# A two-layer encoder with soft and hard mixtures of experts on one core: reordered combine turns, spare products, halved outputs of the large experts

### What does this kernel compute?

```python
h = embed(x, mask)                                    # gather of rows, layer norm
h = h + attention0(layernorm(h))                      # one head, causal
h = h + soft_moe(layernorm(h))                        # 64 experts of 16 slots, hidden 384, gelu
h = h + attention1(layernorm(h))                      # 12 heads of 16, rotary
h = h + switch_moe(layernorm(h))                      # 8 experts of 512 rows, hidden 768, gelu (tanh)

# soft_moe: D = softmax(logits over tokens), C = softmax(logits over slots)
Xs = einsum('bmd,bmnp->bnpd', x, D); Y = einsum('bsd,bms->bmd', expert(layernorm(Xs)), C)
# switch_moe: each token goes to the expert of its largest router logit, up to 511 of them per expert;
# the expert's gelu'd output is scaled by the router's probability
```

### Which lines change?

In the combine stage VectorE's `less_max`, `choose` and `place` move from the end of a turn to the start (the last two by one turn), and the split of `x4` comes ahead of the normed rows `x5`; ScalarE copies `x4hi` before `exp_combine`. TensorE gets spare products of a constant operand (`keep_busy`) in the tower's first slots and at the ends and starts of stages. The large experts' second product, bias, gelu, gate and scatter go in two halves; both of their first weights are split, and the first two row loads issued, inside the combine stage. An extra ScalarE instruction applies each expert stage's function ahead of its first use. In the tower the third group's gathers come earlier, the loads and the split of `phi` later, and the slot stage has three buffers.

```diff
+def keep_busy(pe, T, out, n):
+    for _ in range(n):
+        pe.matmul(out, T["spare"][:, 0:P], T["spare"][:], start=True, stop=True)   # 128x128 by 128x512, F32R
 # tower, sync and gpsimd
+                sp.wait_ge(gathered[0], 16 * GB)
                 sp.dma_start(T["phiT0"][:], ins["phiT"][0:P]).then_inc(phi_in, 16)
...
+                        if e == 0:
+                            gather(2, 2 * (s // 3))
+                            gather(2, 2 * (s // 3) + 1)
...
-                    if s >= 4 and e is not None and e + 2 < NG:
+                    if s >= 4 and e is not None and 2 < e + 2 < NG:
                         gather(e + 2, s - 4)
 # tower, vector
-                    if e == 1 and s in (1, 2):
-                        phi_normed(s - 1)
                     if e == 1 and s in (4, 5):
-                        phi_lo(s - 4)
+                        phi_normed(s - 4)
+                    if e == 2 and s in (1, 2):
+                        phi_lo(s - 1)
 # tower, tensor
+                keep_busy(pe, T, idle_bank, 14)
                 pe.wait_ge(qk_in, 64)
...
                         ).then_inc(qk_product, 1)
+                keep_busy(pe, T, idle_bank, 48)
...
                 def slot(s, e, a, x, n0, n1, n2, f):
+                    if (a == 0 and s != 1) or (a == 1 and s >= 5):
+                        keep_busy(pe, T, idle_bank, 6 if a == 0 and s == 5 else 3)
...
                 each_slot(slot)
+                keep_busy(pe, T, b7, 14)
 # experts, tensor
+                keep_busy(pe, T, idle_bank, 20)
                 turn_rows(0, 0)
+                keep_busy(pe, T, idle_bank, 4)
                 turn_rows(1, 1)
+                keep_busy(pe, T, idle_bank, 0 if routed else 10)
                 each_pair(pe, turn)
+                if not routed:
+                    keep_busy(pe, T, hbank(0, 0), 20)
...
-                        last.then_inc(w2_done, 1)
+                            if (j + 1) % (4 // halves) == 0:      # halves = 2 for the large experts, else 1
+                                last.then_inc(w2_done, 1)
 # experts, scalar
+                act.activation(hf[:, 0, 0:1], T["half"][:, 0:1], act_fn)
                 act.wait_ge(small_in, 16 * (1 if ln is None else 7))
 # large experts, gpsimd
-                            wait_apart(pool, gated, n + 1)
                             for j in range(4):
+                                if j % 2 == 0:
+                                    wait_apart(pool, gated, 2 * n + j // 2 + 1)
 # combine, sync
                 each_turn(turn)
+                for k in range(3):
+                    sp.wait_ge(scattered[k], 32 * ((NPAIR + 2 - k) // 3))
+                for u in range(2):
+                    large.load_rows(sp, u, u)
 # combine, tensor
+                    if t >= NB + 2:
+                        keep_busy(pe, T, bank[:, 3, :], 6)
                     if y is not None:
                         if y == 0:
+                            keep_busy(pe, T, bank[:, 6, :], 18)
...
+                    if t < 2:
+                        keep_busy(pe, T, bank[:, 6, :], 10)
...
+                        if t >= NB:
+                            keep_busy(pe, T, bank[:, 3, :], 4)
 # combine, scalar
+                    if y is not None:
+                        act.wait_ge(S["x4T_done"], y + 1)
+                        past(act, S["v_done"], y)
+                        act.activation(x4hi[:], x4T, ACT.Copy).then_inc(S["x4_hi_ready"], 1)
                     if n is not None:
                         exp_combine(n)
-                    if y is not None:
-                        act.wait_ge(S["x4T_done"], y + 1)
-                        past(act, S["v_done"], y)
-                        act.activation(x4hi[:], x4T, ACT.Copy).then_inc(S["x4_hi_ready"], 1)
...
-                    if t == NB + 4:
-                        act.wait_ge(large.w1_in[0], 48)
-                        act.activation(large.w1hi0[:], large.w1raw[0][:], ACT.Copy).then_inc(large.w1_hi_ready, 1)
+                    if t >= NB + 4:
+                        k = t - NB - 4
+                        act.wait_ge(large.w1_in[k], 48)
+                        act.activation(large.w1hi[k][:], large.w1raw[k][:], ACT.Copy).then_inc(large.w1_hi_ready, 1)
 # combine, vector: after the head maxima
+                    if w is not None:
+                        place(w)
+                    if z is not None:
+                        choose(z)
                     if p is not None:
...
                         dve.tensor_tensor(oT[:], head_out, einvT[:], ALU.mult).then_inc(S["o_ready"], 1)
+                    if n is not None:
+                        less_max(n)
                     if y is not None:
...
                     if r is not None:
                         read_logits(r)
-                    if n is not None:
-                        less_max(n)
-                    if z is not None:
-                        place(z)
-                    if r is not None:
-                        choose(r)
-                    if p is not None:                 # x5
...
                     if y is not None:                 # x4lo, x4both
...
+                    if p is not None:                 # x5
...
```

More of the change, by code:

```diff
@@ L120, in tower_program @@
         T["minus_upper"] = al.sb("minus_upper", [P, 1])
+        T["spare"], T["spare_set"] = al.sb("spare_operand", [P, 4 * P], F32R), al.sem("spare_operand_set")
         T["bank"] = ctx.enter_context(nc.psum_tensor("bank", [P, 8, 512], F32))
@@ L181, in __init__ @@
         else:
-            self.w1hi0, self.w1lo0 = sb("w1hi0", [P, 2, hid], F32R), sb("w1lo0", [P, 2, hid], F32R)
+            self.slots = [sb(f"slot_outputs_then_w1_part{k}", [P, NC * (D + 1)]) for k in range(2)]
+            parts = [w[:, 0:2 * hid].bitcast(F32R).rearrange("p (k h) -> p k h", k=2) for w in self.slots]
+            self.w1hi = [sb("w1hi0", [P, 2, hid], F32R), parts[0]]
+            self.w1lo = [sb("w1lo0", [P, 2, hid], F32R), parts[1]]
+            self.rows = [sb(f"rows{u}", [P, 4, D + DR]) for u in range(2)]
     def load_sums(self, sp, n, u):
@@ L186, in load_sums, with load_rows @@
                      ).then_inc(self.rows_in[u], 16)
+    def load_rows(self, sp, n, u):
+        x = self.src[ds(n * 4 * P, 4 * P), :].rearrange("(p j) d -> p j d", j=4)
+        sp.dma_start(self.rows[u][:, :, 0:D], x[:, :, TAG:]).then_inc(self.rows_in[u], 16)
+        sp.dma_start(self.rows[u][:, :, D:], x[:, :, TAG + P:TAG + D]).then_inc(self.rows_in[u], 16)
     def load_w1(self, sp, n, u):
@@ L322, in tower_phase @@
         nmc = sb("column_neg_max", [P, 2, GB])
-        stage = sb("slot_stage", [P, 2, GB, 1 + D])
+        stage = sb("slot_stage", [P, 3, GB, 1 + D])
         logits, col_max, exped = sem("logits"), sem("col_max"), sem("exped")
@@ L326, in tower_phase @@
         sums_done, stage_ready = sem("slots_summed"), sem("stage_ready")
-        stored = [sem("stored0"), sem("stored1")]
+        stored = [sem(f"stored{k}") for k in range(3)]
         kept, run_max = sb("kept_logits", [P, 3, GB, P]), sb("running_max", [P, 2, GB * P])
@@ L394, in slot @@
                         sp.dma_start(T["xs"][c * P:(c + 1) * P, g * GB:(g + 1) * GB, :],
-                                     stage[:, n2 % 2, :, :]).then_inc(stored[n2 % 2], 16)
+                                     stage[:, n2 % 3, :, :]).then_inc(stored[n2 % 3], 16)
                     if n0 is not None:
@@ L401, in slot @@
                     if n0 == (NG - 1) * NC + 3:
-                        sp.wait_ge(stored[0], 16 * ((NG - 1) * NC // 2 + 1))
+                        for g in range(NG - 3, NG):
+                            sp.wait_ge(stored[g * NC % 3], 16 * (g * NC // 3 + 1))
                         for u in range(2):
@@ L412, in _ @@
                 each_slot(slot)
-                for k in range(2):
-                    sp.wait_ge(stored[k], 16 * NG * NC // 2)
+                for k in range(3):
+                    sp.wait_ge(stored[k], 16 * ((NG * NC + 2 - k) // 3))
                 sp.wait_ge(T["xm_filled"], 16 * NE1 * CAP // (4 * P))
@@ L431, in slot @@
                         rsqrt(xvar, x + 1, xrs[:], xve[:], xrstd)
[L432 to L435, removed]
+                    if s in (0, 3) and e is not None:
+                        rsqrt(evar, 2 * e + 1 + s // 3, rs[:], ve[:], erstd)
+                        if e == 0:
+                            gather(2, 2 * (s // 3))
+                            gather(2, 2 * (s // 3) + 1)
                     if s == 4 and e == 0:
@@ L629, in _ @@
                 st.link(dve.memset(zero[:], 0.0))
+                dve.tensor_copy(T["spare"][:], zero[:].rearrange("p j d -> p (j d)")[:, 0:4 * P]
+                                ).then_inc(T["spare_set"], 1)
+                dve.wait_ge(T["spare_set"], 1)
                 dve.memset(zero[:, :, 1:2], float(NB * P)).then_inc(zeroed, 1)
@@ L714, in take_sums @@
                     act.wait_ge(sums_done, n + 1)
```

(75 more changed lines are left out.)

10 lines of the change are left out of this document (1 added, 9 removed).

### What did one profiled run look like?

The page is one execution under the profiler, slowest core; times in us unless marked ns, Lnnn a source line. Parts: engine busy times, 40 slices in busy tenths (PEclk is TensorE's granted clock), DMA queues, the critical chain, the costliest instruction groups (busy, mean ns, idle before and its releaser), DMA issues. The chain is left out here.

```text
span 1510.8 us, 29471 instructions
## 1 busy us (share of the span) xinstructions
PE 1323.4 (88%) x8968; PEld 1179.3 (78%) x8968; DVE 1010.5 (67%) x2903; ACT 939.4 (62%) x2197; POOL 252.7 (17%) x284
## 2 busy tenths in 40 slices
PE   1799999985899999999999995888888888838995
PEld 1578888874798989999899994787878787737995
DVE  6787776533677777777777762788888888832331
ACT  1378877774666666666666651677777777735451
POOL 5321100000111111111111100011111112120434
PEclk9799999998899999999999997999999999988998
DMA  6036666677466666666666655444444446106642
GB/s 202 21 122 152 162 147 133 153 171 151 147 197 185 193 188 189 198 189 194 187 190 191 189 168 166 132 124 124 129 124 130 128 131 171 59 21 151 135 90 21
DMA packets 202706, 221.13 MB, mean 146 GB/s; under 512 B 30068, under 2 KB 169402, under 8 KB 202608
## 3 DMA queue, kind: packets, MB, share of 16 engines
q1 hardware_dynamic: 170032, 180.15, 43.8%
q10 hardware_dynamic: 24896, 32.80, 6.5%
q0 software_dynamic: 7680, 6.95, 2.4%
HBM read 142.46 MB, written 79.90 MB: 147 GB/s over the span
## 5 line engine op out<-in xcount | busy, mean ns | idle before, releaser
L1092 PE MATMUL bank<-e_w,e_h_full 128*128 128x192 f32 x1920 | 324.5, 326 | 0.3
L1092 PEld LDWEIGHTS bank<-e_w,e_h_full 128*128 128x128 f32 x1920 | 310.6, 190 | 1.2 <-ACT e_h_full L1153 0.8
L1153 ACT ACTIVATE e_h_full<-bank,e_b 128x512 f32<-128x512 f32 x240 | 165.1, 689 | 194.6 <-PE bank L60 194.6
L1548 ACT ACTIVATE probs<-bank,head_neg_max 128x128 f32<-128x128 f32 x384 | 134.9, 391 | 33.9 <-DVE head_neg_max L1655 33.7
L1030 POOL TENSOR_TENSOR e_ln_rstd<-e_ln_var_eps,minus_half 128x4 f32<-128x4 f32 x64 | 64.9, 1014 | 522.5 <-DVE e_ln_var_eps L1203 522.5
L1431 PE MATMUL bank<-slot_out_and_one,combineT 128*128 128x193 f32 x512 | 99.0, 349 | 38.5 <-DVE x4T_hi_over_lo L1733 27.5
L1210 DVE TENSOR_SCALAR e_rows<-e_slot_sums,e_ln_mean_var,e_ln_rstd 128x192 f32<-128x192 f32 x256 | 79.9, 376 | 76.3 <-POOL e_ln_rstd L1030 76.3
L1126 ACT ACTIVATE e_x_full<-bank,e_ln_shift,e_ln_gain 128x512 f32<-128x512 f32 x128 | 92.7, 774 | 55.7 <-PE bank L1065 49.7
L1431 PEld LDWEIGHTS bank<-slot_out_and_one,combineT 128*128 128x128 f32 x512 | 90.0, 202 | 46.2 <-issue 46.2
L859 PE MATMUL bank<-x,dispatch_weights 128*128 128x193 f32 x512 | 98.6, 336 | 17.4 <-ACT slot_stage L717 16.7
L60 PE MATMUL bank<-e_x_hi,e_w1hi 128*128 128x512 f32 x240 | 106.0, 442 | 8.0 <-DVE e_w1lo L1189 4.7
(11 more groups left out here) (241 smaller groups left out, 3021.8 us busy)
## 6 DMA issues: line engine op xcount, KB each, us to landing
slot_sums<-slot_stage SPq DMA_DIRECT2D x64, 386.0 KB, 2.5
e_slot_sums<-slot_sums SPq DMA_DIRECT2D x64, 386.0 KB, 3.6
slot_outputs<-e_stage ACTq DMA_DIRECT2D x64, 384.0 KB, 3.4
slot_out_and_one<-slot_outputs SPq DMA_DIRECT2D x32, 768.0 KB, 4.9
e_w<-in_w SPq DMA_DIRECT2D x64, 288.0 KB, 3.0
slot_logits<-kept_logits SPq DMA_DIRECT2D x64, 256.0 KB, 3.1
slot_logits<-slot_logits SPq DMA_DIRECT2D x32, 512.0 KB, 3.5
e_w1raw<-in_w SPq DMA_DIRECT2D x80, 192.0 KB, 2.7
```

Of the source, the lines that this page charges most:

```text
L1092: last = pe.matmul(ybank(u)[:, j // 2, (j % 2) * D:(j % 2 + 1) * D], hf[:, k, js], w2s[u][:, k, :], start=k == 0, stop=k == MT - 1)
L1153: act.activation(hf[:, m, :], hbank(u, m), act_fn, bias=b1s[:, m, ds(n, 1)]).then_inc(acted, 1)
L1548: last = act.activation(pr[:, s, g, :], bank[:, 4 + s, g * P:(g + 1) * P], ACT.Exp, bias=nmx[:, s, g:g + 1], accum_out=esum[:, s, g:g + 1])
```

### How long did it take before?

| what | value |
|---|---|
| time, median of 3 runs | 1511.62 us (1510.81 to 1511.8) |
| the profiled execution: time; span | 1512.89 us; 1510.8 us |
| busy: TensorE, VectorE, ScalarE, GpSimd | 1323.4, 1010.5, 939.4, 252.7 us |
| mean granted clock of TensorE, share of full | 0.962 |
| 400 to 900 us (small experts): TensorE busy, clock | 500.00 of 500 us, 1.00 |
| 1000 to 1240 us (combine): TensorE, VectorE, ScalarE busy, clock | 211.95, 198.21, 176.01 of 240 us, 1.00 |
| 340 to 380 us (tower's end): TensorE busy, clock | 22.50 of 40 us, 0.81 |
| one combine turn, between the starts of two head maxima on VectorE (1108.77 and 1121.12 us) | 12.35 us |

### What was expected?

No engine fills the combine turn; after the change VectorE's own order becomes its limit. Savings of 16 (combine), 12 (seams), 4 (large experts' start) and 4.5 (end) sum to 36.5 us: 1475 us, 8 times in 10 between 1452 and 1497.

### Faster or slower?

New time over old: 0.9755, so faster.

The kernel takes 1474.66 us after the change (median of four runs, 1469.99 to 1477.22), against 1511.21 us of before on the same occasion: 36.5 us less, a ratio of 0.9755 with a 95% interval of 0.9729 to 0.9780. The execution profiled after took 1469.99 us, its span is 1468.3 us; it is the shortest of the four, so the two traces differ by 42.5 us where the medians differ by 36.5.

What follows compares the result with a forecast made beforehand.

Steps and rivals of the forecast that it cites:

- the combine term: Combine stage: copy ahead of the exponential, maxima moved; turn from about 12.2 to 11.7 us, 16 us over 32 turns.
- The seams: Between stages: if spare products hold TensorE's clock up, 4 us less at each of three seams, 12 us.
- The large experts' start: Second weight's high part and a function's first use leave the chain, rows load earlier: 4 us less.
- The end: Large experts' end: half of the last 7.81 us of products overlaps the first half's gate and scatter, 4.5 us less.
- The way to the other side: 257 spare products, 59 us in all, stand before ready work: about 1535 us; slower by over 0.2% given 0.06.
- The small experts: Small-expert stage: 500 us with TensorE busy throughout, left alone by the change.

### Why the sum was right and several of its terms were not

The forecast was 1475 us, 36.5 us less, and the medians differ by 36.5 us. That agreement is a balance of misses, and so in part luck: the combine term was too small, the tower's body was left out, and the terms for the clock, for the large experts' start and for their end were too large.

**The main cause** is the order of the combine turn. With the old order put back on both engines and all else left as after, the kernel took 1505.59 us, a ratio to before of 0.9917 (0.9886 to 0.9948) where the kernel after has 0.9755 and, timed again, 0.9762. That is 23.5 of the 36 us. A turn went from 12.21 to 11.35 us, with the old order put back to 12.23 us.

**The combine turn: right in mechanism, too small in size.** The prediction read the chain rightly: token maxima on VectorE, exponential on ScalarE, copy of x4's high part, its split on VectorE, next combine product on TensorE. It gave 0.5 us a turn, as it held VectorE's own order to be the new limit at 11.7 us. The measured saving is 0.86 us. The two halves were told apart: with VectorE's old order and ScalarE's new one the turn was 11.69 us, with ScalarE's old and VectorE's new one 11.92 us. So moving the copy ahead of the exponential is worth 0.53 us, moving VectorE's maxima, routing and normed rows 0.29 us; that makes 0.82 of the 0.86 us, so the two add up and neither needs the other. The mis-sized part is VectorE's idle time. The 11.7 us gave it 1.6 us a turn beside 10.1 us of work; from 1000 to 1240 us it was idle 2.1 us a turn before (240 less 198.21 us, over 19.6 turns) and 1.2 us after (240 less 213.81 us, over 21.1 turns). Before, in these 240 us, it waited 17.0 us in 20 turns for the combine product, and ScalarE's softmax waited 22.0 us for VectorE's head maxima; after, neither stands in the list of waits:

```profile
DVE row_inv L1666 <- PE bank L1431: 17.0, 20, 0.9
...
ACT probs L1548 <- DVE head_neg_max L1655: 22.0, 20, 1.1
```

These are lines of before (engine, line, what it waited for: us in total, times, longest). The maxima (1.22 us) fill the first wait, and the head maxima no longer stand behind them. TensorE is now busy for 224.80 of 240 us, so it, and not VectorE, is nearest to full. The Trainium skill's page "PSUM — Partial Sum Buffer" (section "Engine vs sequencer instructions") states that the queues of ScalarE, VectorE and GpSimdE are strictly first in, first out. The traces agree: with VectorE's old order the copy was done at 1110.35 us, and the split that reads it began only at 1112.18, behind the statements ahead of it.

**The seams: the step "if the spare products hold the clock up, 12 us" failed.** They did raise it: the mean granted clock went from 0.962 to 0.979, at the combine stage's start from 0.77 to 0.94. But with all 257 taken out the clock was 0.963 and the time 1476.61 us, a ratio of 0.9741 (0.9700 to 0.9781), not to be told from that with them. The start of the tower gained 1.5 to 3.8 us by them. From the tower's last slot sums to the fourth combine product, over both other seams, it took 598.2 us before, 591.2 to 594.1 us after, and 592.4 us after without the spare products: what was gained there did not come from them, and from what instead is open. At the starts of the small experts and of the combine stage TensorE mostly waited for others (before the change it was busy 3.34 of the 14 us from 366 us on and 8.23 of the 20 us from 920 us on), so a faster product there probably only begins an earlier wait for the same thing. The page "TensorE: Matmul & The Clock Gate" of the Trainium skill (section "Part 1: The HAM clock gate") says that the throttled clock is the default and that activity releases it. The rows agree as to the clock: in the 60 us from 900 us on it was 0.83 with the change but without its spare products, 0.94 and, again, 0.91 with them.

**The large experts' start: 4 us forecast, none came.** The copy of the second weight did leave the chain, and the rows do load earlier (turned from 57.0 us after the last combine product on before the change, from 53.1 us on with no spare products ahead of them). But TensorE's 20 spare products, 7.53 us on the chain after, outlast the load of the rows that they stand ahead of. Without these and the four behind them the first turned rows came 5.4 us sooner than with them, and the end of the first expert's first products 3.4 us sooner. The stretch from the last combine product to the last product of the large experts then took 184.2 us, and with no spare products at all 182.6 us: 4.5 and 6.1 us less than before, where with them it was 188.9 and, again, 187.6 us. The gain is there, and the spare products take it.

**The end: 4.5 us forecast, 1.7 came.** The prediction had the first half's gate and scatter run beside the last half's products. The timeline after shows why they don't:

```profile
1449.35 0.56 DVE L1270 TENSOR_TENSOR e_ysum<-bank,e_b 128x384 f32<-128x384 f32 x1 [6.62 <-PE bank L1116]
1450.00 0.52 ACT L1172 ACTIVATE e_stage<-e_ysum 128x384 f32<-128x384 f32 x1 [3.96 <-DVE e_ysum L1270]
1453.15 0.56 DVE L1270 TENSOR_TENSOR e_ysum<-bank,e_b 128x384 f32<-128x384 f32 x1 [3.24 <-PE bank L1116]
...
1453.69 1.16 DVE L1279 TENSOR_TENSOR e_ysum<-e_stage,e_tags 128x384 f32<-128x384 f32 x2
...
1455.07 1.54 POOL L1068 DMA_INDIRECT out<-e_ysum,e_token_numbers  x1 [4.87 <-DVE e_ysum L1279]
```

The first half's bias and gelu are done at 1450.5 us, but in VectorE's program the second half's bias, which waits for TensorE, stands ahead of the first half's gate. So all four scatters still start after the last product, and only the halved bias, gelu and gate are saved. That is the same kind of order that the combine turn was cured of. The gate ahead of the second bias was not tried.

**What the prediction left out** is the tower's body, where the slot stage has a third buffer. With two buffers instead the kernel took 1487.16 us, and the stretch from the first slot logits to the last slot sums was 4.6 to 6.6 us longer than in the three kernels with three beside it; ScalarE waited there for stores, 17.5 us in five waits. By the times alone (0.9798, 0.9765 to 0.9831, against 0.9762, 0.9716 to 0.9807) the effect isn't separated from none; the waits in the traces are what shows it. How much of the 36 us it is stays open: the trace of before took 285.5 us for that stretch, the first trace after 277.4, the six others with three buffers 285.1 to 288.8, and no trace of before was taken beside those six.

**The way to the other side** was that the spare products cost 59 us. In sum they cost nothing that the times can tell, with intervals of some 6 us: TensorE was busy 48.2 us longer with them (1368.8 against 1320.6 us) and the time was the same, so most ran while it would have waited. The ones ahead of the large experts did not.

The small experts stayed as forecast: TensorE was busy through all of 400 to 880 us in both traces.

### What carries over to other kernels?

In a software pipeline over engines that run in program order, follow one value around the whole turn and ask of each engine what stands in front of the statement that the next engine waits for; work that nobody waits for soon belongs in the place where its engine would idle anyway. Splitting a step in halves brings overlap only if every engine's program has the first half's later steps ahead of the second half's first wait. Spare products that keep a clock up belong where no ready work can come behind them, and their worth is read from the time with and without them, not from the clock.

### What did the runs show of the hardware that was not expected?

- A mean granted clock of 0.963 and one of 0.979 gave the same time (ratios 0.9741 and 0.9755 to 0.9762): without the spare products 107.6 us of the span passed at 0.50, but TensorE was busy for only 54.5 us of these, and in four of the five longest such stretches, at the seams and at the end, for 17.3 of 59.9 us.
- The tower's body with three buffers, the same code but for the spare products that one kernel lacked, took between 277.4 and 288.8 us in seven traces on more than one chip, a spread as large as any single term here other than the turn; a difference of a few us in a stretch with many stores can't be read from one pair of traces. The combine turn, by contrast, was 11.35 us in each of the five traces with the new order.
- The 30 first products of a large expert took 6.92 or 6.93 us in most experts of the chain before and 7.05 to 7.11 us in the eight traces with the change, also without any spare products, at a clock of 1.00 before and after, some 1 us over the stage. The trace after shows where: once in thirty products a weight load waits for ScalarE (from 1370 to 1440 us 1.2 us in 4 waits; in the trace before no such wait stands from 1410 to 1480 us). In one expert that load starts at 1380.64 us, behind a gelu of the hidden units that ended at 1380.59. The change had also put the gelu of the previous expert's outputs (0.93 us, at 1379.08) ahead of that one, where before it came behind all six of them. No run put that alone back, so that it is the whole of the 1 us is not shown.
